# Four heads of score maxima ahead of the attention blocks, and a stacking copy to every second row

**Profiler page.** The page is one execution under the profiler, slowest core; times in us unless marked ns, Lnnn a source line. Parts: engine busy times, 40 slices in busy tenths (PEclk is TensorE's granted clock), DMA queues, the critical chain, the costliest instruction groups (busy, mean ns, idle before and its releaser), DMA issues.

```text
span 304.8 us, 3806 instructions; the slowest of 8 cores (302.6 to 304.9 us)
## 1 busy us (share of the span) xinstructions
PE 275.5 (90%) x1420; PEld 134.5 (44%) x1420; DVE 181.5 (60%) x284; ACT 142.5 (47%) x226; POOL 12.4 (4%) x26
## 2 busy tenths in 40 slices
PE   0379959999999998999998898999999999999995
PEld 0279933446445443222323453444444444444442
DVE  0195979897999578862427769973525343431113
ACT  1624756543416475768877715651515151421110
POOL 0002100000000002010100020000000000000000
PEclk9999999998799999999999899999999999999999
DMA  3999998199920050004904132196000000000003
GB/s 103 340 342 337 333 312 249 34 121 121 121 32 9 19 206 0 19 0 117 313 3 156 52 110 97 25 335 260 4 1 0 0 2 0 0 2 0 0 0 138
DMA packets 8272, 32.86 MB, mean 108 GB/s; under 512 B 1184, under 2 KB 4896, under 8 KB 6176
## 3 DMA queue, kind: packets, MB, share of 16 engines
q1 hardware_dynamic: 8256, 32.64, 38.0%
HBM read 27.92 MB, written 1.05 MB: 95 GB/s over the span
## 4 chain that ended last, share of the span: by engine, by line
PE 72%; DVE 11%; DMA 7%; ACT 5%; issue 2%; SPq 2%; POOL 0%; DVEq 0%; ACTq 0%; POOLq 0%
PE ring L417 19%; PE pair L652 13%; PE pair L417 12%; PE ring L539 9%; DVE mx L1071 4%; DMA mods_w<-in_t 4%; PE pair L425 3%; PE pair L509 3%; PE pair L507 3%; DMA attn_area<-qhl 2%; PE pair L549 2%; PE pair L609 2%; PE pair L458 2%; PE ring L609 2%; ACT osb L798 1%
## 5 line engine op out<-in xcount | busy, mean ns | idle before, releaser
L1071 DVE TENSOR_REDUCE mx<-pair 128x1 f32<-128x512 f32 x64 | 39.4, 682 | 7.5 <-PE pair L507 7.2
L652 PE MATMUL pair<-hT,attn_area 128*128 128x512 f16 x192 | 43.6, 379 | 0.0
L417 PE MATMUL pair<-nx,attn_area 128*128 128x512 f16 x168 | 38.1, 379 | 1.0 <-DVE nx L1017 0.5
L417 PE MATMUL ring<-nx,attn_area 128*128 128x512 f16 x168 | 37.4, 379 | 0.0
L791 ACT ACTIVATE probs<-pair 128x512 f32<-128x512 f32 x64 | 33.1, 603 | 2.8 <-PE pair L509 2.5
L539 PE MATMUL ring<-probs,v 128*64 128x512 f32 x128 | 31.0, 604 | 2.1 <-ACT osb L798 2.0
L652 PEld LDWEIGHTS pair<-hT,attn_area 128*128 128x128 f16 x192 | 18.8, 98 | 22.7
L417 PE MATMUL ring<-nx,wqkvo 128*128 128x512 f16 x96 | 24.0, 416 | 3.3 <-DVE nx L1015 3.1
L417 PEld LDWEIGHTS pair<-nx,attn_area 128*128 128x128 f16 x168 | 16.0, 98 | 22.0 <-DVE nx L1017 2.9
L872 ACT CAST hT<-qb 128x512 f16<-128x512 f32 x16 | 9.9, 618 | 33.4 <-DVE qb L1223 32.0
L417 PEld LDWEIGHTS ring<-nx,attn_area 128*128 128x128 f16 x168 | 16.4, 98 | 19.8
(11 more groups left out here) (141 smaller groups left out, 349.7 us busy)
## 6 DMA issues: line engine op xcount, KB each, us to landing
mods_w<-in_gud SPq DMA_DIRECT2D x4, 1536.0 KB, 9.2
mods_w<-in_t SPq DMA_DIRECT2D x1, 3072.0 KB, 15.1
attn_area<-qhl SPq DMA_DIRECT2D x24, 128.0 KB, 6.9
stage<-in_gud SPq DMA_DIRECT2D x2, 1536.0 KB, 7.7
probs<-in_gud SPq DMA_DIRECT2D x2, 1536.0 KB, 8.2
probs<-in_w_proj SPq DMA_DIRECT2D x4, 512.0 KB, 9.2
mods_w<-in_t SPq DMA_DIRECT2D x1, 2048.0 KB, 19.1
attn_area<-in_wqkvo SPq DMA_DIRECT2D x2, 1024.0 KB, 23.8
```

The source lines that it names most:

```text
L417: mm = nc.tensor.matmul(ps, lhs(p, k), rhs(q, k), start=(k == 0 and p + q == 0), stop=(k == KT - 1 and (p, q) == PARTS[-1]))
L652: mm = nc.tensor.matmul(bank[m], wdn[:, f // GF % 4, p, f % GF, m * P:(m + 1) * P], hT[:, q, f % 3, :], start=(f == 0 and p + q == 0), sto ...
L1071: nc.vector.tensor_reduce(mx[:, h, t:t + 1], bank[n], AX_X, ALU.max).then_inc(bank_free[n], 1)
```

**Timings so far.**

| | before |
|---|---|
| median of 3 runs | 330.07 us |
| the profiled execution's own time | 307.04 us |
| span of its slowest core | 304.9 us |
| TensorE busy | 275.5 us (90%) |
| VectorE busy | 181.5 us (60%) |
| ScalarE busy | 142.5 us (47%) |
| maxima on VectorE (L1071), 64 tiles | 39.4 us, 682 ns each |
| stacking DMAs (attn_area<-qhl), 24 of 128 KB | 6.9 us from issue to landing (median) |

**Computes.**

```python
def block(x, time_emb):
    nx = ada_rmsnorm(x, time_emb, w_norm1, t1_w1, t1_b1, t1_w2, t1_b2)
    q, k, v = (heads(nx @ w + b) for w, b in ((wq, bq), (wk, bk), (wv, bv)))
    q = q * cos + rotate_half(q) * sin
    k = k * cos + rotate_half(k) * sin
    probs = softmax(q @ k.T / sqrt(32))
    x = x + (probs @ v) @ wo + bo
    nx = ada_rmsnorm(x, time_emb, w_norm2, t2_w1, t2_b1, t2_w2, t2_b2)
    return x + (gelu(nx @ w_gate) * (nx @ w_up)) @ w_down

def ada_rmsnorm(x, t, weight, w1, b1, w2, b2):
    scale, shift = split(silu(t @ w1 + b1) @ w2 + b2)
    return x * rsqrt(mean(x * x) + eps) * weight * (1 + scale) + shift
```

**Change tried.** Instead of seven heads, the maxima of four heads are taken ahead of the blocks; blocks 0 and 1 hold two heads' each, blocks 2 to 9 one head's. The first maxima stand ahead of V's projection and of the first t2 product in TensorE's order. The t2 products 1 to 8 move from ahead of block 0 and blocks 0 to 4 into blocks 2 to 9. VectorE rotates the last pair (Q of heads 8 to 15) behind the first 16 maxima, and takes all of wo's low part (`low(3)`) there. The mrow transposes follow blocks 2, 6 and 10 instead of 1, 5 and 9. A stacking DMA writes every second row of a 32-row block instead of 16 rows in sequence. wo is staged in a buffer of its own, and its load no longer waits for `emb_done`.

```diff
--- before.py
+++ after.py
@@ -32,7 +32,7 @@
 SLOTS = 8
 BANKS = 6
 PARTS = [(0, 0), (0, 1), (1, 0)]
-LEAD = 7
+INIT = 4
 EARLY = 2
 
 
@@ -83,11 +83,11 @@
 
 
 
-AFTER_QK = [("v", 0, 0), ("v", 0, 1), ("t2", 0), ("max", 0, 0), ("max", 0, 1), ("max", 1, 0), ("v", 1, 0), ("max", 1, 1), ("v", 1, 1),
-            ("max", 2, 0), ("max", 2, 1), ("t2", 1), ("max", 3, 0), ("v", 2, 0), ("max", 3, 1), ("v", 2, 1), ("max", 4, 0), ("t2", 2),
-            ("max", 4, 1), ("mt", 0), ("max", 5, 0), ("v", 3, 0), ("max", 5, 1), ("v", 3, 1), ("max", 6, 0), ("t2", 3), ("max", 6, 1)]
-MT_STEP = {g: HT * (g + 1) - LEAD for g in range(1, KT)}
-T2_STEP = {4 + h: h for h in range(5)}
+AFTER_QK = [("max", 0, 0), ("max", 0, 1), ("v", 0, 0), ("v", 0, 1), ("max", 1, 0), ("t2", 0), ("max", 1, 1), ("v", 1, 0), ("v", 1, 1),
+            ("max", 2, 0), ("v", 2, 0), ("max", 2, 1), ("v", 2, 1), ("max", 3, 0), ("max", 3, 1), ("v", 3, 0), ("mt", 0), ("v", 3, 1)]
+MAX_STEP = {0: (4, 5), 1: (6, 7), **{b: (b + 6,) for b in range(2, H - 6)}}
+MT_STEP = {g: HT * g - 2 for g in range(1, KT)}
+T2_STEP = {n: n + 1 for n in range(1, 2 * KT + 1)}
 
 WO_STEP = {H - 3: [(0, 0), (0, 1)], H - 2: [(1, 0), (1, 1)]}
 PV_STEP = {2 * i + 2: i for i in range(H // 2 - 1)}
@@ -118,14 +118,20 @@
     return [(2 * (b // 2) + c, 2 * (b % 2) + k) for k in range(2) for c in range(2)]
 
 
+def block_max(b, t):
+
+    units = [(h, q) for h in MAX_STEP.get(b, ()) for q in range(TT)]
+    n = len(units) // TT
+    return units[t * n:(t + 1) * n]
+
+
 def bank_uses():
 
-    uses = [("max", h, t) for h in range(LEAD) for t in range(TT)]
+    uses = [("max", h, t) for h in range(INIT) for t in range(TT)]
     for b in range(H):
         for t, (h, k) in enumerate(block_probs(b)):
             uses.append(("probs", h, k))
-            if b + LEAD < H:
-                uses.append(("max", b + LEAD, t))
+            uses += [("max", *unit) for unit in block_max(b, t)]
     return uses
 
 
@@ -226,7 +232,7 @@
                  probs_flat[:, 0:GROUP_W], sb("stage3", [P, GROUP_W])[:, :]]
 
         stage_qkvo = [attn_flat[:, m * 2 * KT * D:(m + 1) * 2 * KT * D].bitcast(F32) for m in range(2)]
-        stage_qkvo += [stage[3][:, 0:KT * D], osb[:, :, :].rearrange("p t d -> p (t d)")]
+        stage_qkvo += [stage[3][:, 0:KT * D], sb("stage_o", [P, KT * D])[:, :]]
         x2_squares = osb[:, :, :]
         ux = v[:, :, :, :].rearrange("p t i c -> p (t i c)")[:, 0:KT * D].bitcast(F16).rearrange("p (q k s) -> p q k s", q=2, k=KT)
         inv_all = rope[:, 0, :]
@@ -311,7 +317,6 @@
                 sp.dma_start(stage_qkvo[m], w["wqkvo"][m]).then_inc(staged_qkvo[m], 16)
             sp.dma_start(rope[:, :, :], w["rope"]).then_inc(rope_in, 16)
             sp.dma_start(stage_qkvo[2], w["wqkvo"][2]).then_inc(staged_qkvo[2], 16)
-            sp.wait_ge(emb_done, 1)
             sp.dma_start(stage_qkvo[3], w["wqkvo"][3]).then_inc(staged_qkvo[3], 16)
             sp.wait_ge(mlp2, 1)
             sp.dma_start(mods_w[:, :, :], w["t2"]).then_inc(t2_in, 16)
@@ -327,8 +332,8 @@
                         for block_row, of in enumerate((0, 1, 0) if m == "k" else (0, 0, 1)):
                             if of != part:
                                 continue
-                            at = block_row * HD + c * (HD // 2)
-                            sp.dma_start(dst[at:at + HD // 2, r * HP:(r + 1) * HP, :], qhl[:, n % 2, c, part, :]).then_inc(stacked[n], 16)
+                            at = block_row * HD + c
+                            sp.dma_start(dst[at:at + HD - 1:2, r * HP:(r + 1) * HP, :], qhl[:, n % 2, c, part, :]).then_inc(stacked[n], 16)
 
             def maxima(g):
                 sp.wait_ge(*ring_read("mt", g))
@@ -510,8 +515,8 @@
                 mm.then_inc(bank_filled[n], 1)
 
             def score_maxima(h, j):
-                if h % HP == 0 and j == 0:
-                    for n in (2 * (h // HP), 2 * (h // HP) + 1):
+                if h == 0 and j == 0:
+                    for n in (0, 1):
                         pe.wait_ge(stacked[n], 16 * 6)
                 for t in (2 * j, 2 * j + 1):
                     scores("max", h, t)
@@ -570,8 +575,11 @@
                     pe.wait_ge(mrow_in[b // HT], 16)
                 for t, (h, k) in enumerate(block_probs(b)):
                     scores("probs", h, k)
-                    if b + LEAD < H:
-                        scores("max", b + LEAD, t)
+                    for head, q in block_max(b, t):
+                        if (head, q) == (HP, 0):
+                            for n in (2, 3):
+                                pe.wait_ge(stacked[n], 16 * 6)
+                        scores("max", head, q)
                 for m, k in WO_STEP.get(b, []):
                     project_output(m, k)
                 if b:
@@ -749,19 +757,15 @@
             rope_bias(0, 0)
             rope_bias(0, 1)
             high(3)
-            for n in range(4):
-                if n < 3:
-                    rope_bias(n + 1, 0)
-                    rope_bias(n + 1, 1)
-                else:
-                    v_high(0)
+            def residual_bias(k):
+                nc.scalar.activation(xT[:, k, :], xT[:, k, :], ACT.Identity, bias=shift_bo[:, k:k + 1]).then_inc(bias_added, 1)
+
+            for n in range(3):
+                rope_bias(n + 1, 0)
+                rope_bias(n + 1, 1)
                 rope_high(n)
-            exponential(1)
-
             act.wait_ge(emb_step, 8)
             act.wait_ge(normed, KT)
-            for k in range(KT):
-                nc.scalar.activation(xT[:, k, :], xT[:, k, :], ACT.Identity, bias=shift_bo[:, k:k + 1]).then_inc(bias_added, 1)
 
             def t2_part(n):
 
@@ -776,13 +780,15 @@
                     act.wait_ge(mrow_in[g - 2], 16)
                 nc.scalar.copy(mrow[96:128, g % 2, :], ring[k][:, :].bitcast(F16)[96:128, 0:S]).then_inc(ring_free[k], 1)
 
-            for kind, n, *part in AFTER_QK[3:]:
-                if kind == "v" and part == [1]:
-                    v_high(n)
-                elif kind == "mt":
-                    maxima_row(n)
-                elif kind == "t2":
-                    t2_part(n)
+            v_high(0)
+            for k in range(KT):
+                residual_bias(k)
+            for n in range(1, KT - 1):
+                v_high(n)
+            maxima_row(0)
+            rope_high(3)
+            v_high(KT - 1)
+            exponential(1)
 
             def exponentials(h, k):
 
@@ -1072,28 +1078,25 @@
 
             low(2, range(KT))
             dve.wait_ge(rope_in, 16)
-            for n in range(4):
-                if 0 < n <= HALF_PAIRS:
+            for n in range(3):
+                if n:
                     rotated_low(n - 1)
                 rotation_products(n)
-                if n > HALF_PAIRS:
-                    rotated_low(n - 1)
                 rotate(n)
-                low(3, ((0, 1), (2,), (), ())[n])
-            rotated_low(3)
-            low(3, (3,))
-
+            rotation_products(3)
+            rotated_low(2)
+            for h in range(INIT):
+                for t in range(TT):
+                    head_max(h, t)
             k, before = RING[("t2", 0)]
             dve.wait_ge(ring_filled[k], before + 1)
             nc.vector.tensor_tensor(z[:, 1, :], ring[k][:, 0:KT], vec("t2_b1"), ALU.add).then_inc(z_set, 1)
             dve.wait_ge(z_set, 2)
             dve.sem_inc(ring_free[k], 1)
-            for use in AFTER_QK[3:]:
-                if use[0] == "max":
-                    for t in (2 * use[2], 2 * use[2] + 1):
-                        head_max(use[1], t)
-                    if use == ("max", 0, 0):
-                        silu(1)
+            rotate(3)
+            rotated_low(3)
+            silu(1)
+            low(3, range(KT))
 
             def turn_sums(i):
 
@@ -1123,9 +1126,9 @@
                 nc.vector.scalar_tensor_tensor(out=dst[1], in0=src, scalar=W_SCALE, in1=dst[0], op0=ALU.mult, op1=ALU.subtract).then_inc(g_lo, 1)
 
             for b in range(H):
-                if b + LEAD < H:
-                    for t in range(TT):
-                        head_max(b + LEAD, t)
+                for t in range(TT):
+                    for head, q in block_max(b, t):
+                        head_max(head, q)
                 if b in PV_STEP:
                     turn_sums(PV_STEP[b])
                     if PV_STEP[b] % 2:
```

**Outcome.** The kernel now needs 5.2% more time.

The changed kernel is slower: 1.0524 times the kernel before, 95% interval [1.0479, 1.0570]. The medians are 346.82 us against 329.88; both hold runs in which some cores ran disturbed, and the ratio is taken from undisturbed runs alone (323.56 and 323.66 us against 307.48 and 307.49), 16.1 us.

What follows compares the result with a forecast made beforehand. Bound first by stacking copies, then VectorE's maxima, then TensorE: a front gaining nothing to 2 us and 3.3 us lost in blocks 2 to 9 gave +1.5 to +4.5, likeliest +3, so 333.0 us, range 327.5 to 338.

Steps and rivals of the forecast that it cites:

- the wait ahead of the first maximum's product: Ahead of block 0: the product waits for the stacking copies until 74.59; every second row ends that some 4 us earlier.
- The sum of VectorE's work: Up to the end of block 1: 32 reductions, last rotation, wo's low part and a sigmoid, 25 us, so 98 without waits.
- TensorE's clock sagged as forecast: Ahead of block 2: TensorE's clock sags in idle time before its products; counted within 3 to 6 us of waiting.
- the front gains nothing to 2 us: Ahead of block 2: it begins at 101 to 104, so the earlier start of the reductions is largely paid back.
- the wait on top of VectorE's 25 us: Up to the end of block 1: VectorE waits for ScalarE and TensorE, put at 3 to 6 us.
- 3.3 us lost: Blocks 2 to 9: five more t2 products at 0.66 us each lengthen them by 3.3 us.
- Behind block 10 nothing changes: After block 10: the kernel runs as before, with no gain or loss.

**Why the prediction missed.**

The direction was right, the size was not: 333.0 us was forecast, with 338 as the upper bound and a chance of 0.18 for slower by over 2%, and 346.82 came. By ratio, 5.2% instead of 0.9%. In what follows "the front" is the stretch from the last projection's copy on ScalarE to the product with V that stands in attention block 2, and "the blocks" is the stretch from there to the product with V in block 12.

**What held.** The copies to every second row land sooner (2.4 us and not 6.9), so the wait ahead of the first maximum's product ends earlier. The sum of VectorE's work held: 25 us were forecast from the first reduction to the end of block 1, and it was busy for 25.6. VectorE reduced the 16 tiles of blocks 0 and 1 without a gap, in 10.00 us. TensorE's clock sagged as forecast, though not only in idle time.

**First step that failed: "the front gains nothing to 2 us".** (By the forecast's own figures, block 2 at 101 to 104 against 102.8, it was 1.8 gained to 1.2 lost, and so it went into the sum.) The front lost 7.8 us, 45.0 against 37.2 on the slowest cores, and the scores of block 2 began at 109.1. The term that was mis-sized is the wait on top of VectorE's 25 us: 3 to 6 us were allowed, and of the 38.6 us from the first reduction (70.67) to the last one of block 1 (109.25) VectorE was idle for 13.0.

Of these, 7.6 us lie between the first 16 reductions, which were done at 88.3, where they had been done at 87.8. Their score products stood on TensorE behind V's products and a t2 product (a part of the second modulation) of 4.74 us, which had run during the copies' wait before. With V's first product and that t2 product put back ahead of the maxima the kernel took 1.0261 times the kernel before, and 1.0371 without (both with the two queue orders below mended). Part of the 7.6 us is TensorE's clock, which fell at this place on six cores: on the two where it stayed up the same four waits came to 4.3 us and the front to 41.6. With orders and fillers mended the front took 35.2 us on the cores that kept the full clock in it, and 38.2 on the slowest: the forecast's gain was there once the others fed VectorE.

A second wait was not seen at all. The sync engine issues in program order, and the DMA of the first maxima row (the four heads' negated maxima, which block 0's score products need) stood behind the stacking of the pair that is now rotated last: ready at 91.2, issued at 95.58, block 0 at 98.20. With that DMA moved ahead alone, block 0 began at 93.2 and the ratio was 1.0449 and not 1.0524.

**Second step that failed: "3.3 us lost" in blocks 2 to 9.** The blocks grew by 10.6 us on the slowest cores, from 40.4 to 51.0, and to 49.6 in the median of the eight. The term counted five t2 products at 0.66 us. Their size was right: with four of them moved ahead of the stretch it took 45.0 us in the median instead of 47.5 (both queue orders mended in either kernel), 0.63 each, so five are about 3.1 us. What the forecast put at nothing, without a reason, is that the maxima of later heads now end one block later.

GpSimd negates the maxima of heads 8 to 11 before it divides the results of heads 0 to 3 by their sums; those maxima now end in block 5 and not 4, so ScalarE waited 3.86 us for the quotient, and again 3.85 us four blocks later. With the division put first the blocks took 47.5 us in the median instead of 49.6 (47.4 instead of 51.0 on the slowest cores), though the whole kernel's ratio fell only to 1.0478. The remaining 4 us are placed by the traces and not by a run of their own: 1.1 in block 2, behind which a maxima row's transposition now stands; 2.0 in block 9, which now holds a head's maxima, behind VectorE's work on the sums; 0.9 ahead of block 12. With seven heads ahead of the blocks and the t2 products where they were, the blocks took 40.4 us again.

**Third step that failed: "Behind block 10 nothing changes".** Heads 12 to 15 now end in block 9, so their row is made behind block 10, and block 12 waits for its DMA of 2.58 us. With the queue orders mended this costs 0.9 us, a small part of the 10.6.

**Main cause.** The change moved work out of waits into stretches that had none. The kernel before was full: V's first product, the first t2 product, the last rotation and wo's low part ran while the copies were under way, and three more t2 products while VectorE reduced. The faster copies removed a wait that was already used: put alone into the kernel before they gave 0.9991 [0.9965, 1.0016]. The redistribution then cost 7.8 us ahead of the product with V in block 2 and 10.6 us behind it, of which mending two queue orders gave back 4.7 us and TensorE's old order of fillers 3.4, and some 8 us remained, 7.1 of them in the blocks. With the distribution undone too, but the last rotation still behind the first maxima, 1.0145 remained: the blocks were back at 40.4 us, and ahead of block 2 VectorE's 4.8 us of rotation and wo's low part stand on the chain. There the front took 40.2 to 40.6 us on four cores and 43.1 on the two slowest, at a lower clock, against 36.6 to 37.1 before: some 3.4 us go with the order and up to 2.9 with the clock. The kernel before with the faster copies alone differs from this one only in the place of the last rotation and of wo's low part, in wo's own buffer with its earlier load, in ScalarE's order that goes with the rotation, and in the place of the first row's DMA, and it lost nothing; so the rest lies in these. That it is the first two is read from the chain; no run put them back one by one.

**What to carry to other kernels.**

Before a wait is shortened, look at what runs in it: work that fills a wait must be done somewhere, and a faster copy gains only what was idle. When an instruction's input comes later, look at everything behind it in that engine's program order, queues that issue DMAs included: two such orders that had cost nothing turned into waits here. Sum each engine's work by stretches for all engines at once; a sum for the limiting engine alone is a lower bound that holds only if the others feed it. Work that is moved by one block stands beside other work there, so its price is to be read block by block.

**What was not expected of the hardware.**

The stacking copies ran at about 120 GB/s into 16 rows in sequence and landed in 6.9 us; into every second of 32 rows they landed in 2.4 us. The Trainium skill, "SBUF — State Buffer", section "Door 1: The DMA port swizzle", has four neighbouring partitions share one of 16 ports, and partitions 32 apart too. By that, 16 rows in sequence reach four ports and every second of 32 reaches eight; at that page's 435 GB/s for 16 ports, four would give an estimated 109 GB/s. The measured plateau, 98 to 130 GB/s and mostly about 120, with copies to other row blocks in flight too, lies near it.

GpSimd's small operations took about three times as long beside a VectorE addition. In the changed kernel's timeline L1065 is the rotation's sum, L392 and L394 make the negated maxima's two parts:

```profile
88.66 1.29 DVE L1065 TENSOR_TENSOR y<-hT,x2T 128x512 f32<-128x512 f32 x2 [0.31 <-DVE z L1093]
88.77 0.64 POOL L392 CAST nm<-nmf 128x16 f16<-128x16 f32 x1
89.50 0.54 POOL L394 TENSOR_TENSOR nm<-nmf,nm 128x16 f16<-128x16 f32 x1
```

They took 0.64 and 0.54 us; in the kernel before, beside reductions out of PSUM, they took 0.20 and 0.22, at 88.29 and 88.58. The maxima row waits for them. The Trainium skill, "SBUF — State Buffer", section "Who interferes with whom", says that a VectorE instruction with two SBUF inputs contends with a GpSimd instruction that reads SBUF; the trace agrees, as the same operations ran at full pace where VectorE was reducing.

TensorE's granted clock fell behind waits, and also with no wait ahead of it. The view by stretches of the changed kernel (length; busy time and count of TensorE, its weight loads, VectorE, ScalarE and GpSimd; then the granted clock, the DMA share and GB/s):

```profile
70.00:80.00 10.00, 10.00 (x50) 6.72 (x49) 5.64 (x10) 3.15 (x5) 0.00 (x0) 0.70 0.17 49
...
90.00:100.00 10.00, 4.40 (x15) 1.55 (x16) 4.96 (x11) 3.11 (x6) 0.03 (x1) 0.55 0.34 92
...
130.00:140.00 10.00, 8.43 (x36) 3.10 (x33) 5.80 (x10) 5.99 (x13) 0.51 (x1) 0.83 0.01 2
```

The means of 0.70, 0.55 and 0.83 are mixtures of its two levels, 1.2 and 2.4 GHz. In the first stretch the profile shows no idle time of TensorE; the 32 one-column products of the first t2 product stand in it and took 4.74 us, where they took 3.63 on a core whose clock stayed up. The low clock of the second came after TensorE had waited 2.48 us for the negation on GpSimd, and it held through the wait of 5.43 us for the maxima row and on to 104.6. Ahead of the low clock in the third it had waited 0.84 us for exponentials, which stood behind the division. Behind that wait a product with V took 2.93 us and not 1.87, so this wait cost more than its own length.

What the clock is worth in the front shows where cores of one run differ. With queue orders and fillers mended, the cores at a granted clock of 1.00 there took 35.2 us for it, and those at 0.82 took 38.1.
